# Two small loads begun on ScalarE's queue, and x of chunk 1 loaded ahead of the weights of v

## What was changed

SyncE's list loads x of chunk 1 ahead of wv instead of behind it, and no longer holds the loads of the columns and of the gate's bias rows; these stand at the head of ScalarE's list. The order of the computing instructions on every engine is unchanged.

```diff
             load_first(0)
             load_first(1)
             load_first(2)
+            load_x(1)
             load_weight("wv")
-            load_x(1)
-            sp.dma_start(cols[:, :], columns).then_inc(s_cols_in, 16)
-            sp.dma_start(bias_raw, gate_rows).then_inc(s_gate_bias_in, 16)
             load_rows(slice(0, 1), s_bv_in)
             sp.dma_start(adj[:, :], adj_heads).then_inc(s_adj_in, 16)
             load_x(2)
...
+            act.dma_start(cols[:, :], columns).then_inc(s_cols_in, 16)
+            act.dma_start(bias_raw, gate_rows).then_inc(s_gate_bias_in, 16)
             act.wait_ge(s_set, FIRST_SETS)
             act.activation(warm[:, :], ones[:, 0:1], ACT.Exp).then_inc(s_warm, 1)
             act.activation(ones_rows[:, :], ones[:, :], ACT.Copy).then_inc(s_ones, 1)
```

## What the kernel has to compute

```
def _layernorm(x, eps=1e-5):
    m = mean(x); v = mean((x - m)**2)
    return (x - m) / sqrt(v + eps)

def _L0(x, mask):
    q, k, v = heads(x @ Wq + bq), heads(x @ Wk + bk), heads(x @ Wv + bv)   # 6 heads of 64
    probs = softmax(q @ k.T / sqrt(64) + where(mask, 0, -9e15))
    return (probs @ v) @ Wf + bf

def _L1(x, adj):
    h = x @ W                                   # 12 heads of 32
    th = tanh(h)
    attn = th @ w_src + (th @ w_dst).T          # per head
    attn = where(attn >= 0, attn, 0.2 * attn)
    attn = softmax(where(adj, attn, -999.0))
    f = elu(attn @ h + b)
    gate = sigmoid(x @ H_w.T + H_b)
    return gate * f + (1 - gate) * x

x = _layernorm(x + _L0(x, adj))
x = _layernorm(x + _L1(x, adj))
```

## Where the time went without the edit

| | before |
|---|---|
| time, median of 3 runs | 146.22 us |
| time of the profiled execution | 145.98 us |
| span of its slowest core (core 6) | 144.1 us |
| spans of the 8 cores | 142.9 to 144.1 us |
| TensorE matmul busy | 127.9 us (89%) |
| VectorE busy | 103.0 us (71%) |
| ScalarE busy | 73.2 us (51%) |
| GpSimd busy | 61.5 us (43%) |
| share of the chain that ended last: TensorE | 66% |
| share of it: VectorE, DMA | 13%, 8% |

### Its profile

The page is one execution under the profiler, slowest core; times in us unless marked ns, Lnnn a source line. Parts: engine busy times, 40 slices in busy tenths (PEclk is TensorE's granted clock), DMA queues, the critical chain, the costliest instruction groups (busy, mean ns, idle before and its releaser), DMA issues.

```text
span 144.1 us, 3768 instructions; the slowest of 8 cores (142.9 to 144.1 us)
## 1 busy us (share of the span) xinstructions
PE 127.9 (89%) x1504; PEld 120.7 (84%) x1504; DVE 103.0 (71%) x198; ACT 73.2 (51%) x156; POOL 61.5 (43%) x70
## 2 busy tenths in 40 slices
PE   5989799999999999998999999999899999997000
PEld 5979699999999989997799799998889998996000
DVE  0383824574326986759659898795999799998991
ACT  4366474714560455035433673973857289592500
POOL 8920045809992650169902034252004244424180
PEclk9999999999999999999999999999999999999555
DMA  3999999500000000000000000000001300002005
GB/s 90 248 296 249 314 354 330 223 2 0 5 0 0 7 5 0 5 0 0 13 19 0 5 14 14 5 0 0 18 14 27 116 0 2 5 0 114 0 0 218
DMA packets 4277, 9.75 MB, mean 68 GB/s; under 512 B 1106, under 2 KB 1940, under 8 KB 4260
## 3 DMA queue, kind: packets, MB, share of 16 engines
q1 hardware_dynamic: 4260, 9.51, 21.2%
HBM read 7.74 MB, written 1.77 MB: 66 GB/s over the span
## 4 chain that ended last, share of the span: by engine, by line
PE 66%; DVE 13%; DMA 8%; ACT 4%; issue 4%; SPq 2%; POOL 1%; POOLq 1%; ACTq 0%; DVEq 0%
PE bank L1106 14%; PE bank L1108 13%; PE bank L1107 13%; PE bank L1279 8%; PE bank L1123 8%; DMA cols<-columns 8%; DVE gate_bias L751 2%; PE bank L1204 2%; PE bank L1185 2%; PE bank L1256 2%; PE bank L1241 2%; DVE no_edge L845 1%; DVE x L831 1%; DVE stats L892 1%; ACT a L549 1%
## 5 line engine op out<-in xcount | busy, mean ns | idle before, releaser
L402 POOL TENSOR_TENSOR a<-a,max 128x768 f32<-128x768 f32 x8 | 12.4, 1556 | 18.7 <-DVE max L855 18.7
L374 POOL TENSOR_TENSOR s<-s,stat 128x768 f32<-128x768 f32 x4 | 5.9, 1474 | 17.7 <-DVE stat L801 17.7
L1279 PEld LDWEIGHTS bank<-h_and_values,p1T 64*64 64x64 f32 x384 | 11.5, 135 | 0.8 <-ACT p1T L559 0.4
L1279 PE MATMUL bank<-h_and_values,p1T 64*64 64x33 f32 x384 | 12.0, 220 | 0.0
L493 ACT ACTIVATE qT<-bank,cols 128x256 f32<-128x256 f32 x12 | 5.7, 476 | 11.7 <-PE bank L1108 11.1
L528 ACT ACTIVATE h_and_values<-bank 128x384 f32<-128x384 f32 x8 | 3.9, 490 | 11.7 <-PE bank L1108 11.7
L805 DVE TENSOR_REDUCE stat<-s 128x12 f32<-128x768 f32 x4 | 3.8, 953 | 7.6 <-ACT s L502 7.6
L1106 PE MATMUL bank<-xh,wq_hi 128*128 128x256 f32 x27 | 8.2, 303 | 1.0 <-DVE xl L764 1.0
L553 ACT ACTIVATE a<-a 128x768 f32<-128x768 f32 x8 | 6.8, 846 | 4.0 <-POOL a L402 4.0
L549 ACT ACTIVATE a<-bank 128x384 f32<-128x384 f32 x16 | 7.2, 500 | 3.2 <-PE bank L1256 3.2
L850 DVE COPY_PREDICATED_SCALAR a<-no_edge,masked_val 128x768 f32 x8 | 8.7, 1090 | 0.0
(11 more groups left out here) (146 smaller groups left out, 435.2 us busy)
## 6 DMA issues: line engine op xcount, KB each, us to landing
a<-first SPq DMA_DIRECT2D x3, 512.0 KB, 6.3
x_token<-x_tok SPq DMA_DIRECT2D x4, 384.0 KB, 15.8
x<-x_feat SPq DMA_DIRECT2D x3, 384.0 KB, 11.1
out<-z SPq DMA_DIRECT2D x3, 384.0 KB, 2.8
p1T<-wv SPq DMA_DIRECT2D x1, 576.0 KB, 9.7
h_and_values<-wf SPq DMA_DIRECT2D x1, 576.0 KB, 12.5
h_and_values<-w SPq DMA_DIRECT2D x1, 576.0 KB, 13.5
z<-hw_t SPq DMA_DIRECT2D x1, 576.0 KB, 16.7
```

The lines of the kernel that those rows point to most:

```text
L374: pool.tensor_tensor(s0_blocks(c), s0_blocks(c), over_nodes(stat0[c % 2][:, 0, :], G * 2 * J0), ALU.subtract).then_inc(s_sub0, 1)
L402: pool.tensor_tensor(a1_blocks(c, part), a1_blocks(c, part), over_nodes(max1_blocks(c, part), OWN // 2), ALU.subtract).then_inc(s_sub1, 1)
L1279: mm = pe.matmul(averages(c, g)[half_of(b), head, :], p1T[half_of(b), g, q // 2 * KT + f, q % 2, :], values[c][half_of(b), g, head, :], st ...
```

## Measured

Slower: a run takes 1.2% more time than it did.

The change made the kernel slower. Its comparable executions ran from 146.83 to 148.71 us (six of them, median 147.77 us, between the two in the middle) beside 146.20 us for the kernel before: a ratio of 1.0115, 95% interval 1.008 to 1.0151. The profiled execution is the fastest of the ten, so what its profile shows is the smaller part of the loss.

The account below looks back on a forecast made before the run. The prediction took the loads to bound the first 17 us, the part the change acts on. With `qk(1, 0)` 0.1 to 0.2 us earlier, 146.22 less 0.15 gave about 146.1 us, range 145.5 to 146.8.

Parts of the forecast that it names:

- The columns are the last link before `qk(1, 0)`: Before chunk 1's q and k: columns land at about 14.59 us, copies take 0.7; loading them first removes this link.
- The later of the two loads now carries wv: ScalarE's list: wv lands about 13.2 us, its 1.17 us precede x's 0.85; `qk(1, 0)` near 16.2, 0.1 to 0.2 earlier.
- The two issues on ScalarE cost nothing: Kernel start: issuing both small loads from ScalarE costs 0, as it idles 2.77 us before the first load lands.
- the way to the other side: Kernel start: tiny packets delay later loads 1.3 us; about 147.3 us, or 146.7 if half is lost; slower over 0.2%: 0.24.
- Behind `qk(1, 0)` TensorE hardly waits: After chunk 1's q and k begin at 16.33 us: the start's gain or loss should mostly reach the end.

## Afterwards

### Why the prediction was wrong

The prediction gave 146.1 us (145.5 to 146.8): slightly faster. Measured were 147.8 us in the median of the compared runs, 1.15% slower (0.8% to 1.5%).

The main cause of the loss is that the two small loads are begun in the first instant, together with the first large one. With the two put back behind the large loads, and only wv and x of chunk 1 swapped, the kernel was 0.13% slower (-0.07% to 0.32%): the loss is gone. With only the two small loads begun early it was 0.51% slower (0.04% to 0.98%), and the first piece of x, wq and wk landed at 5.97 to 6.60 us on half of the cores instead of 4.2 to 5.4. With the same two loads on the same queue, but begun behind the first high halves, near 5 us, the piece landed as before and the ratio was 1.0018, with 1 in its interval. That the swap adds to the loss of the early loads, because it takes away the slack that absorbs a late start, is argued from the traces; the times of the two parts and of the whole are too uncertain to show it.

Point by point (`qk(1, 0)` are the matmuls for q and k of chunk 1, which need the low half of x):

- *The columns are the last link before `qk(1, 0)`, and the change takes them away.* Right on the slowest core before, where they ended VectorE's wait at 14.59 us; after, their copies wait for nothing. On four of the eight cores TensorE had not waited there before, so there was little to gain.
- *The later of the two loads now carries wv, and its high half of 1.17 us stands ahead of x's.* Right as a mechanism. With the swap alone wv's high half began at 12.17 to 13.38 us (forecast 13.2), `qk(1, 0)` at 15.12 to 16.60 (forecast 16.2). The price was read on the slowest core alone, where x and the columns were late anyway; on the average of the eight cores `qk(1, 0)` moved 0.45 us back.
- *The two issues on ScalarE cost nothing, for it sits idle for 2.77 us before the first load lands.* This is the step that failed. ScalarE's time is indeed free. But the step priced only the issuing engine, and the first piece did not land as before. It landed as late as 7.25 us in the changed kernel, 2.05 us later on its slowest core than on the slowest core before. How the delay splits between the small packets and ScalarE's table load, which the two issues push from 0.73 to 1.76 us, no run shows.
- *As the way to the other side: the tiny packets, ahead of everything, delay all behind them by up to 1.3 us, for 146.7 to 147.3 us.* This is near to what happened, at too small a price. The late pieces came 1.1 to 2.5 us behind the mean of before (4.84 us), not on every core but on four of eight in each of the four profiles with these loads on ScalarE's queue at the start. One late core can set the time of a kernel that ends with its slowest core.
- *Behind `qk(1, 0)` TensorE hardly waits, so what the start gains or loses reaches the end.* This held only in part. In the changed kernel with x's high half put ahead of wv's, `qk(1, 0)` began 0.4 us earlier on average than before the change, and TensorE then stood up to 1.53 us for k of chunk 0; the kernel was 0.73% slower than before the change.
- *What the prediction did not have: the clock.* TensorE's matmuls on the identity end at 6.04 us. Where the piece came at 7.25, it stood 2.18 us, and its granted clock was 0.56 in the 3 us from 9 us on, with 1.2 GHz as the lower level. Among the 48 cores of the compared executions of the change seven had a mean clock of 0.946 to 0.958; none of 80 with the swap alone, none of 72 with the later issue. With only the early loads the three executions with such a core took 146.89 to 147.15 us, the three without 145.58 to 146.31, which is no slower than before. Only one of the seven was traced, so where the clock fell in the others is not known. The kernel before has such cores too, in three of 25 executions of one batch (147.93 to 148.45 us, outside the comparison).

How the late start and the fallen clock share 1.15% stays open. With a longer start of TensorE (16 matmuls in place of 12) a core under 0.959 was left once in 32, and the kernel was still 1.42% slower (0.99% to 1.85%): on its slowest core the wait for x behind wv, 1.63 us, took what the shorter first stand had won. With x's high half put ahead of wv's that wait was gone, and the kernel was 0.73% slower (0.48% to 0.99%), now with a core of low clock as the slowest in six of ten executions. That the two fixes together would bring the kernel level was not tried.

### What to carry to other kernels

Issuing a load from an idle engine costs that engine nothing, but the load can still cost another load: here two small loads begun in the first microsecond held up the first large one, for which ScalarE, VectorE and TensorE all waited. Price a new issue by what is under way on the DMA engines at that moment. When two loads are swapped, look at the instructions that wait for them too: with the swap alone ScalarE stood 2.22 us for wv with x already in its buffer. Putting x's instruction first started `qk(1, 0)` 1.3 us earlier on average than in the changed kernel, though the time fell by only 0.4%, within the intervals. And read a start on all cores, not on the slowest one: only half of the cores were late here, and not the same ones in every profile.

### What the runs showed of the hardware

- The delay of the first piece is not spread evenly. In each of the four profiled kernels with the small loads on ScalarE's queue at the start, exactly one core of each of the pairs (0,1), (2,3), (4,5), (6,7) had it late (5.97 us or more) and the other did not (5.23 us or less): 1, 2, 5, 7 in the changed kernel, 1, 3, 5, 7 in two others and 0, 3, 5, 7 in the fourth. With the small loads ahead on SyncE's own queue all eight were late (5.93 to 6.82 us). Each of these is one execution, and what the two cores of a pair contend for was not tested.
- A late start of 1.5 us alone can cost nothing. With the small loads on ScalarE's queue and the order of wv and x unchanged, the profiled execution took 145.58 us with four late cores: TensorE stood 1.39 us on core 7 and its clock did not fall.
- TensorE's granted clock fell to 0.50 behind a stand of 2.18 us at the start, and behind one of 1.94 us ahead of `qk(1, 0)`. Behind stands of 1.39 us at the start and of 1.63 us ahead of `qk(1, 0)` it stayed at 1.00. A core on which it fell had a mean clock of 0.952 or 0.955 over the kernel.
- 6 KB on a queue of their own took 8.6 us to land when issued at 5.09 us, with the large loads under way, and 3.8 us on the quickest core when issued at 0.74 us beside the first large load. At the head of SyncE's own list, ahead of that load, they took 1.6 to 1.8 us.
